# Two output buffers in place of four in a channel-wise two-layer network

**Trace summary.** The page is one execution under the profiler, slowest core; times in us unless marked ns, Lnnn a source line. Parts: engine busy times, 40 slices in busy tenths (PEclk is TensorE's granted clock), DMA queues, the critical chain, the costliest instruction groups (busy, mean ns, idle before and its releaser), DMA issues.

```text
span 1402.8 us, 25665 instructions
## 1 busy us (share of the span) xinstructions
PE 1398.2 (100%) x6151; PEld 1154.0 (82%) x6151; DVE 1221.6 (87%) x1415; ACT 1062.7 (76%) x1547; POOL 533.0 (38%) x999
## 2 busy tenths in 40 slices
PE   9999999999999999999999999999999999999998
PEld 6888888888888888888888888888888888888887
DVE  8988888898888988888888888898888988888885
ACT  7777777777777777777777777777777777777777
POOL 3642433424334244343442433424334244343430
PEclk9999999999999999999999999999999999999999
DMA  9999999999999999999999999999999999999996
GB/s 381 419 423 423 423 423 423 413 412 407 416 405 403 414 407 414 407 407 411 408 413 411 405 412 408 409 414 403 415 408 406 418 404 415 410 402 419 403 410 273
DMA packets 121835, 571.43 MB, mean 407 GB/s; under 512 B 13664, under 2 KB 13920, under 8 KB 89440
## 3 DMA queue, kind: packets, MB, share of 16 engines
q1 hardware_dynamic: 121824, 571.30, 100.6%
HBM read 302.81 MB, written 268.44 MB: 407 GB/s over the span
## 4 chain that ended last, share of the span: by engine, by line
PE 99%; ACT 0%; DMA 0%; issue 0%; ACTq 0%
PE h_psum L381 16%; PE h_psum L382 16%; PE h_psum L383 16%; PE y_psum L442 16%; PE y_psum L443 16%; PE y_psum L444 16%; ACT y_out L497 0%; PE h_psum L390 0%; DMA lead_head<-lead_first 0%; PE h_psum L408 0%; PE y_psum L420 0%; PE h_psum L409 0%; PE h_psum L401 0%; PE y_psum L424 0%; PE y_psum L428 0%
## 5 line engine op out<-in xcount | busy, mean ns | idle before, releaser
L497 ACT ACTIVATE y_out<-y_psum,norm_now 128x512 f32<-128x512 f32 x1024 | 712.6, 788 | 0.0
L309 DVE TENSOR_TENSOR x_lo<-x_raw,x_hi 128x1024 fp32r<-128x1024 f32 x508 | 622.6, 1226 | 17.5
L474 ACT ACTIVATE h_hi<-h_psum,norm_now 128x512 fp32r<-128x512 f32 x254 | 198.2, 780 | 329.7 <-PE h_psum L383 325.6
L443 PE MATMUL y_psum<-h_lo,w_hi 128*128 128x512 f32 x1020 | 396.7, 389 | 0.0
L444 PE MATMUL y_psum<-h_hi,w_lo 128*128 128x512 f32 x1020 | 396.7, 389 | 0.0
L442 PE MATMUL y_psum<-h_hi,w_hi 128*128 128x512 f32 x1020 | 396.7, 389 | 0.0
L381 PE MATMUL h_psum<-x_hi,w_hi 128*128 128x512 f32 x1016 | 395.2, 389 | 0.0
L382 PE MATMUL h_psum<-x_lo,w_hi 128*128 128x512 f32 x1016 | 395.2, 389 | 0.0
L383 PE MATMUL h_psum<-x_hi,w_lo 128*128 128x512 f32 x1016 | 395.2, 389 | 0.0
L314 DVE CAST x_hi<-x_raw 128x1024 fp32r<-128x1024 f32 x506 | 347.6, 687 | 2.0 <-DMA x_raw<-x 2.0
L230 POOL TENSOR_TENSOR norm_now<-par_now,rinv 128x5 f32<-128x5 f32 x62 | 36.2, 585 | 731.5 <-ACT y_out L497 731.4
(11 more groups left out here) (63 smaller groups left out, 396.0 us busy)
## 6 DMA issues: line engine op xcount, KB each, us to landing
out<-y_out SPq DMA_DIRECT2D x508, 512.0 KB, 8.6
x_raw<-x SPq DMA_DIRECT2D x253, 1024.0 KB, 11.2
w_raw<-weights SPq DMA_DIRECT2D x63, 512.0 KB, 11.1
lead_raw<-lead SPq DMA_DIRECT2D x8, 256.0 KB, 4.8
out<-y_out SPq DMA_DIRECT2D x7, 256.0 KB, 2.1
x_raw<-lead_x SPq DMA_DIRECT2D x2, 512.0 KB, 6.5
par<-params SPq DMA_DIRECT2D x1, 775.0 KB, 14.7
lead_head<-lead_first SPq DMA_DIRECT2D x1, 512.0 KB, 3.7
```

The source lines that it names most:

```text
L309: dve.tensor_tensor(x_lo[:, slot, cols], x_raw[:, slot, cols], x_hi[:, slot, cols].bitcast(F32), ALU.subtract).then_inc(x_split, 1)
L443: pe.matmul(acc, wh, hl[:, cols], start=False, stop=False)
L474: act.activation(to[:, slot, :], h_psum[:, slot, :], ACT_FN.Relu, **norm(0, w_slot)).then_inc(h_done, parts)
L497: act.activation(y_out[:, slot, chunk(j)][:, cols], y_bank(j, n)[:, cols], ACT_FN.Sigmoid, **norm(1 + j, w_slot)).then_inc(y_done, 1)
```

**Starting point.**

| What | Before |
|---|---|
| Median of 3 runs | 1404.77 us |
| Profiled execution, its own time and its span | 1404.58 us, 1402.8 us |
| TensorE busy | 1398.2 us (100%) |
| VectorE busy | 1221.6 us (87%) |
| ScalarE busy | 1062.7 us (76%) |
| Share of TensorE in the chain of waits | 99% |
| Transfers, mean over the span | 407 GB/s |
| Transfers, from 60 to 200 us | 423 GB/s |
| Stores of half a unit, median from issue to landing | 8.6 us |
| Loads of x, median from issue to landing | 11.2 us |

**Reference program.**

```python
h = einsum('bdc,cid->bci', x, W1) + b1
h = (h - m1) * (g1 * rsqrt(v1 + EPS)) + be1
h = relu(h)
y = einsum('bci,cdi->bcd', h, W2) + b2
y = (y - m2) * (g2 * rsqrt(v2 + EPS)) + be2
w = sigmoid(transpose(y, (0, 2, 1)))
```

**Change tried.**

`y_out` has two slots in place of four, and there are two semaphores for its stores in place of four. Unit u uses slot u mod 2, and ScalarE waits, before the first chunk of unit u, for the two half stores of unit u-2 (before: u-4). The counts that are waited for follow. The order of instructions on every engine stays the same.

```diff
+Y_SLOTS = 2
...
-        y_out = sb("y_out", [P, X_SLOTS, J * NB])
+        y_out = sb("y_out", [P, Y_SLOTS, J * NB])
...
-        out_stored = [sem(f"out_stored{s}") for s in range(X_SLOTS)]
+        out_stored = [sem(f"out_stored{s}") for s in range(Y_SLOTS)]
...
-                    unit, slot = U_BODY * g + k, k % X_SLOTS
+                    unit, slot = U_BODY * g + k, k % Y_SLOTS
...
-            for s in range(X_SLOTS):
-                stores = HALVES * UNITS // X_SLOTS + (J - HALVES if s >= X_SLOTS - 2 else 0) + (1 if s == X_SLOTS - 1 else 0)
+            for s in range(Y_SLOTS):
+                stores = HALVES * UNITS // Y_SLOTS + J - HALVES + s
...
             def finish_y(unit, k, stored, final):
-                slot, w_slot = k % X_SLOTS, k // Q % W_SLOTS
+                slot, w_slot = k % Y_SLOTS, k // Q % W_SLOTS
...
-                    stored = None if first and k < X_SLOTS else DMA * HALVES * (U_BODY // X_SLOTS * g + k // X_SLOTS)
+                    stored = None if first and k < Y_SLOTS else DMA * HALVES * (U_BODY // Y_SLOTS * g + k // Y_SLOTS)
```

**Estimate beforehand.** The prediction took TensorE to bound the kernel at 5.44 us a unit; the two-slot ring would add 255 x 0.05 = 13 us, including 3 to 4 us from the start, giving 1417 us, range 1406 to 1450 us.

**Outcome.** New time over old: 1.0153, so slower.

The kernel with two slots takes 1428.14 us (median of 4 runs, 1420.04 to 1430.16) against 1404.74 us (4 runs, 1404.7 to 1406.5): 23.4 us more in the medians, and a ratio of 1.0153 with a 95% interval of 1.0139 to 1.0168. The medians alone would give 1.0167; the runs of the new kernel lie 10 us apart while those of the old one lie within 2 us. The profiled execution of the new kernel is the longest of its four (1430.16 us, a span of 1428.4 against 1402.8 us), so its losses are those of a long run.

What follows compares the result with a forecast made beforehand.

Steps and rivals of the forecast that it cites:

- TensorE bounds the kernel: Whole kernel: the chain of waits is 99% matmuls, a unit takes 5.44 us, and TensorE's work stays untouched.
- the deficit: Second half stores around 705 us: about 7.9 us to land, 8.9 and 9.7 us taken, 1.0 to 1.8 us late.
- ScalarE may start its evictions up to 3.0 us late: Each unit's eviction: a drained y bank is wanted again at 718.90, so a lag of 3.0 us is absorbed first.
- landings would shorten once the ring holds the kernel back: Stores after the change: a slower unit lets the nearly full queue drain, so landings fall to near 8.0 us.
- The alternative of unchanged landings: Whole run: if landings stayed at 9.3 us, a unit would need 6.15 us, 13% more; the prediction rejected this.
- the start's backlog: Early kernel: stores land about 3.5 us too late, at a cost of 3 to 4 us within the 13 us.
- the ring settles at 1% more: All units: 5.49 us a unit with landing near 8.0 us, 255 x 0.05 = 13 us in all.
- the forecast's formula: Time per unit in the ring: landing plus 0.2 plus 2.8 us, divided by 2.
- the backlog could drain and leave 1406 us: First hundred microseconds: landings fall under 7.9 us, the lag absorbs the rest; within 0.2% had chance 0.18.

**Why the forecast of slower held and its size fell short.**

The main cause: with two slots, ScalarE and the stores form a ring that has to turn in 10.88 us, two units of TensorE's work: ScalarE may write a unit's output only when both half stores of the unit two before have landed. A turn is the eviction, the issue and the wake-up, 3.06 us, plus the landing of the unit's second half store (its time from issue until the data are there), which may thus take 7.8 us. Over 208 units from 239 us on a turn took 11.07 us, which is a mean landing of 8.0 us. With the four slots kept and only the wait moved to the unit two before, the kernel took 1422.6 us, near the 1428.14 us of the change and with overlapping intervals; with the wait three units before it took 1404.93 us, as before the change. With two slots and the wait for the second store moved behind two chunks it took 1407.8 us.

- That TensorE bounds the kernel and that nothing but the wait is changed: right. The wait alone, with the old buffer, cost 17.7 us, against the 23.4 us of the change, with intervals that overlap.
- That the old trace already told the deficit: right. The second half stores had 7.9 us and took 8.9 and 9.7 us. The median of all stores, 8.6 us, would have understated it, for first halves landed in 5.9 to 7.3 us and second halves in 8.6 to 10.2 us from 700 to 760 us. Only the later one is waited for.
- That ScalarE may start its evictions up to 3.0 us late before TensorE has to wait for a bank: it agrees with the traces. Three units of depth left eight waits of at most 2.1 us and no cost, and in the changed kernel 331.9 us of waiting for stores cost only 23 us of time, most of the rest in place of ScalarE's old 325.6 us of waiting for TensorE.
- That landings would shorten once the ring holds the kernel back: right. Second half stores landed in about 9.4 us before, around 700 us, and in 8.0 us on average after. The alternative of unchanged landings, 13% slower, did not come.
- That the start's backlog costs 3 to 4 us: right, 4.1 us (18 matmuls of 0.227 us in the first 50 us).
- That the ring settles at 1% more, 5.49 us a unit with about 8.0 us of landing, and 13 us in all: the landing came out and the price put on it was too small. The loss was 23.4 us, and behind the start 19.3 us against the 9 to 10 us of the forecast. A unit took 5.533 us, 0.09 us over TensorE's 5.44, where the forecast had 0.05. With 8.0 us of landing and its own 3.0 us for the rest of a turn, the forecast's formula gives 5.50 us; with the 3.06 us that the rest took it gives 5.53. The excess is a small difference of large terms: 0.1 us more in a turn is 0.05 us a unit and 13 us over the kernel. No row gave the 8.0 us, so that the landing came out so near is partly luck: by the same formula 7.8 us would have meant no steady loss, and 8.2 us one of 48 us (estimates).
- That the backlog could drain and leave 1406 us: it drained (landings of 12.8 us at 23 us, 7.0 us at 34 us), and from 50 to 200 us only one matmul was lost. But the landings grew again, from at most 8.3 us between 60 and 126 us to as much as 10.1 us between 126 and 239 us, and the ring went over its time.

What brings the mean over 7.8 us is the weight load that comes once per channel. In the stretches read, second half stores landed in about 7 us, and the two units behind a weight load in 8.2 to 9.6 us. Around 705 us, with 9.44 and 7.08 us by turns, two turns took 22.63 us where TensorE needed 21.76; where the long landing was 8.4 us, they took 21.6 us and nothing was lost. With two slots and without the weight loads stores landed in 5.4 to 7.4 us from 700 to 800 us and the kernel took 1410.65 us, all of the excess in its first 50 us. Whether the place of the load in the queue or its bytes do it, this run doesn't separate, and what makes the long landing longer at one time than at another stays open.

The delay of a store seems to come from what is issued ahead of it more than from what is issued behind. With each load of x held until just before the stores, second halves landed in 8.4 to 9.7 us even with nothing issued behind them for 3 us, and the kernel took 1598.84 us.

The Trainium skill, in "DMA: Bandwidth & Descriptors", section "Two DMAs through the same engine are not ordered", says that descriptors of a queue start in order but are pipelined, with separate read and write sides, so that a later one can be complete before an earlier one has finished writing. The trace agrees: in the old kernel a load of x issued at 702.49 us landed after 10.9 us, at 713.4, while the first half store issued after it, at 705.68, landed at 711.7. So the landing of a store isn't simply the time of all the bytes issued ahead of it.

The Trainium skill, in "DMA: Bandwidth & Descriptors", section "Anatomy of one DMA — SWDGE (gpsimd) path", fits a transfer issued by GpSimd with a fixed 2.0 us for setup and completion, plus its bytes at 436 GB/s; for 256 KB that is an estimate of 2.6 us. Here SyncE issues, and the stores of 256 KB at the end, with little beside them, landed in 2.1 us (median of 7), less than that. With another 0.6 us for 256 KB more at 423 GB/s, a lone half store would take an estimated 2.7 us; the 7 to 9 us in the steady state are thus mostly the company it has.

**What to carry to other kernels.**

For a buffer of n slots behind an engine, write down the turn: fill, issue, landing of the last store, wake-up; it must fit into n units of the bounding engine's time. Take the mean landing of the transfer that is waited for last, by its place in the pattern, and not the median of the group: the change cost nothing at three units (13.3 us allowed) and 1.5% at two (7.8 us allowed, 7.1 to 9.6 needed, 8.0 on average), while the median of all stores of the new kernel is 7.3 us and would look safe. Where the landing is that near to the limit, give the forecast as a range: 0.1 us of it was worth 13 us. If slots are short, a wait for each half at its first use can be worth nearly as much as a slot: here it gave back 20 of the 23 us.

**What the runs showed that was not expected.**

- Behind the one weight load of 512 KB per channel, 6% of the bytes, the next two second half stores landed in up to 9.6 us where the others took 7.1 us. That is more than the load's own time at 423 GB/s (1.2 us). Without the weight loads no store from 700 to 800 us took over 7.4 us.
- Moving the issue of loads by two to three us, with the same bytes, cost 12% on top of the change (1598.84 against 1428.14 us), through second half landings of 9.15 us on average in place of 8.26 (eight of each, from 705 to 747 us). In a ring of two slots a microsecond of landing counts half a microsecond in every unit.
- The kernels in which the ring is just over its time vary more from run to run: 1420.04 to 1430.16 us with two slots and 1420.77 to 1436.92 us with the wait alone, against 1404.56 to 1406.2 us with the wait three units back. The kernel with late loads, far over its time, kept within 1596.57 to 1600.13 us.
